# First two masked products split between GpSimd and VectorE, scores masked in PSUM, eight counts in eight adjacent half units

### Which function is being tuned?

```python
h = _layernorm(x) * (1 + cb) + sb                      # x is 4 x 1024 x 128
scores = softmax(h @ Wr + br)                          # 4096 tokens, 64 experts
order = argsort(-scores, axis=0)                       # tokens sorted per expert
sorted_vals = take_along_axis(scores, order, axis=0)
group_score = sorted_vals.reshape(Tq, 64, 64).sum(axis=1)
# the best Tq * 16 groups stay: every score at or above a threshold is kept
fs = where(mask, scores, 0)
fs = fs / (fs.sum(axis=-1, keepdims=True) + 1e-6)
up   = einsum('td,edh->teh', h, Wup) + bup             # 64 experts x 32 hidden
gate = einsum('td,edh->teh', h, Wgate) + bgate
hid  = silu(up) * gate * fs[:, :, None]
out  = einsum('teh,ehd->td', hid, Wdown) + fs @ bdown
x = x + gb * out
```

### What was edited?

GpSimd makes the first two products of the second phase without a mask, after pairs 60 and 61 of the first phase; VectorE applies threshold and mask to them in one operation each. The scores are copied to PSUM before they are masked, and the masks and their remainders are made from the copy in PSUM. The counts stand behind half units 118 to 125. Unit 3 is no longer split. The denominator is taken at k = 3 and k = 6 of the pairs 1 and 3 instead of 6 and 11. Ahead of the routing, a buffer of the exponentials becomes four deep, one of two filler matmuls (`KEEP_BUSY`) goes, and one copy (`keep_y(2)`) moves ahead of two others.

```diff
-SPLIT = tuple(q for q in range(3, UNITS) if q % 2 == 1)
-COUNT_AFTER = (117, 118, 120, 121, 123, 124, 126, 127)
+SPLIT = tuple(q for q in range(5, UNITS) if q % 2 == 1)
+COUNT_AFTER = tuple(range(118, 126))
+FIRST_AFTER = (60, 61)
-KEEP_BUSY = 2
+KEEP_BUSY = 1
...
+                if q in FIRST_AFTER:
+                    i = FIRST_AFTER.index(q)
+                    pool.wait_ge(cmp_done, 1)
+                    pool.wait_ge(scores_dup, 64)
+                    pool.wait_ge(fetched[i], 16)
+                    nc.gpsimd.tensor_tensor(flat(hid_at(i)), flat(back[:, i]), gated[:, 0:2 * CH],
+                                            ALU.mult).then_inc(first_made, 1)
...
             keep_y(0)
+            keep_y(2)
             imaginary(6)
             imaginary(7)
-            keep_y(2)
...
-                if g >= 2:
-                    act.wait_ge(prob_ready, g - 1)
...
-            act.wait_ge(pair_made, UNITS)
...
             def keep_high(c):
                 act.wait_ge(kept_ready, c + 1)
-                nc.scalar.activation(kept[:, CH * c:CH * (c + 1)], gated[:, CH * c:CH * (c + 1)],
+                nc.scalar.activation(kept[:, CH * c:CH * (c + 1)], bank[4 + c % 4],
                                      ACT.Copy).then_inc(kept_hi_ready, 1)
             def into_psum(c):
+                if c >= 4:
+                    act.wait_ge(hid_ready, KT * (c // 2 - 1))
+                    act.wait_ge(kept_lo_ready, c - 3)
                 nc.scalar.copy(bank[4 + c % 4], gated[:, CH * c:CH * (c + 1)]).then_inc(gated_ps, 1)
...
+            for c in range(2):
+                into_psum(c)
             nc.scalar.activation(wdown_hi[:, :, :], odd_down, ACT.Copy).then_inc(wdown_high, 1)
             for c in range(2):
                 keep_high(c)
+            for c in range(2, 4):
                 into_psum(c)
...
             def keep(c):
-                g = gated[:, CH * c:CH * (c + 1)]
-                v.scalar_tensor_tensor(out=g, in0=g, scalar=vth[:, 2:3], in1=g,
+                g = bank[4 + c % 4]
+                dve.wait_ge(gated_ps, c + 1)
+                v.scalar_tensor_tensor(out=g, in0=gated[:, CH * c:CH * (c + 1)], scalar=vth[:, 2:3], in1=g,
                                        op0=ALU.is_ge, op1=ALU.mult).then_inc(kept_ready, 1)
...
-                    factor = wide_ps[n % 2][:, :]
-                    if n == 0 and k < 3:
-                        dve.wait_ge(kept_ready, 2)
-                        factor = gated[:, 0:2 * CH]
-                    else:
-                        dve.wait_ge(gated_ps, 2 * n + 2)
...
+                    if n == 0 and k < 2:
+                        dve.wait_ge(first_made, k + 1)
+                        v.scalar_tensor_tensor(out=flat(hid_at(q)), in0=gated[:, 0:2 * CH], scalar=vth[:, 2:3],
+                                               in1=flat(hid_at(q)), op0=ALU.is_ge,
+                                               op1=ALU.mult).then_inc(hid_ready, 1)
+                        if k == 1:
+                            keep(0)
+                            keep(1)
+                        continue
+                    dve.wait_ge(kept_hi_ready, 2 * n + 2)
+                    v.tensor_tensor(flat(hid_at(q)), flat(product_in(q)), wide_ps[n % 2][:, :],
+                                    ALU.mult).then_inc(hid_ready, 1)
...
-                    if n in (1, 3) and k == 6:
+                    if n in (1, 3) and k == 3:
                         dve.wait_ge(den_rows, (n + 1) // 2)
                         v.tensor_copy(den_sb[:, :], bank[5][0:NCH, :]).then_inc(den_kept, 1)
-                    if n in (1, 3) and k == 11:
+                    if n in (1, 3) and k == 6:
                         dve.wait_ge(den_turned, (n + 1) // 2)
...
-                    if n == 1 and k in (8, 9):
-                        keep(k - 4)
+                    if n == 1 and k in (10, 11):
+                        keep(k - 6)
...
-            keep(0)
-            keep(1)
             for n in range(NPAIR):
                 hidden(n)
...
-                    if n in (1, 3) and k == 7:
+                    if n in (1, 3) and k == 4:
                         pe.wait_ge(den_kept, (n + 1) // 2)
```

More of the change, by code:

```diff
@@ L228, in build @@
         h2lo = put(stage(r_yf), "h2lo", [P, TOK], F32R)
-        logit = put(stage(r_vf), "logit", [P, 2, 8, E])
+        logit = put(stage(r_vf), "logit", [P, AH, 8, E])
         s = stage(r_freq)
@@ L395, in build @@
         kept_ready = sem("kept_ready")
+        first_made = sem("first_made")
+        row_sel_ready = sem("row_sel_ready")
         kept_hi_ready = sem("kept_hi_ready")
@@ L439, in product_at, with hid_at, flat @@
             return (stay[0], stay[1], stay[2])[i // 3][:, i % 3]
+        def hid_at(q):
+            return hid[:, (q + 2) % RING]
+        def flat(view):
+            return view.rearrange("p s c -> p (s c)")
         def product_in(q):
@@ L591, in _ @@
                     pool.wait_ge(down_mm, SPLIT[j - 2] + 1)
-                nc.gpsimd.tensor_tensor(hid_lo[:, j % 2], hid[:, q % RING], hid_hi[:, j % 2].bitcast(F32),
+                nc.gpsimd.tensor_tensor(hid_lo[:, j % 2], hid_at(q), hid_hi[:, j % 2].bitcast(F32),
                                         ALU.subtract).then_inc(low_made, 1)
@@ L733, in exponents @@
                 act.wait_ge(max_ready, g + 1)
-                if g >= 2:
-                    act.wait_ge(prob_ready, g - 1)
                 for j in range(8):
-                    ins = nc.scalar.activation(logit[:, g % 2, j, :], logit_bank[g][:, E * j:E * (j + 1)], ACT.Exp,
+                    ins = nc.scalar.activation(logit[:, g, j, :], logit_bank[g][:, E * j:E * (j + 1)], ACT.Exp,
                                                bias=sm[:, g, 1, j:j + 1], accum_out=sm[:, g, 2, j:j + 1])
@@ L790, in _ @@
                     round_input(2 + ROUND_AFTER.index(q))
-            act.wait_ge(h2_lo, NCH)
-            act.wait_ge(ld_cst, 16)
-            nc.scalar.copy(row_sel[:, :], cst_sb[:, C_ROW:C_ALL])
             act.wait_ge(gate_mm, UNITS)
-            act.wait_ge(pair_made, UNITS)
             act.wait_ge(silu_ready, UNITS)
@@ L829, in round_high @@
                 act.wait_ge(hid_ready, SPLIT[j] + 1)
+                if j == 0:
+                    act.wait_ge(pair_made, UNITS)
                 if j >= 2:
                     act.wait_ge(down_mm, SPLIT[j - 2] + 1)
-                nc.scalar.activation(hid_hi[:, j % 2], hid[:, SPLIT[j] % RING], ACT.Copy).then_inc(high_made, 1)
+                nc.scalar.activation(hid_hi[:, j % 2], hid_at(SPLIT[j]), ACT.Copy).then_inc(high_made, 1)
+            for c in range(2):
+                into_psum(c)
             nc.scalar.activation(wdown_hi[:, :, :], odd_down, ACT.Copy).then_inc(wdown_high, 1)
@@ L836, in _ @@
                 keep_high(c)
+            for c in range(2, 4):
                 into_psum(c)
+            act.wait_ge(h2_lo, NCH)
+            act.wait_ge(ld_cst, 16)
+            nc.scalar.copy(row_sel[:, :], cst_sb[:, C_ROW:C_ALL]).then_inc(row_sel_ready, 1)
             for q in range(UNITS):
@@ L844, in _ @@
                     round_high(SPLIT.index(q))
[L845 to L849, removed]
-                if n == 1 and k in (13, 14):
[L851 to L856, removed]
+                if n == 0 and k in (10, 11):
+                    keep_high(k - 8)
+                if n == 1 and k in (8, 9):
+                    act.wait_ge(den_read, 1)
+                    into_psum(k - 4)
+                if n == 1 and k in (13, 14):
+                    keep_high(k - 9)
+                if n == 2 and k in (2, 3):
+                    into_psum(k + 4)
+                if n == 2 and k in (8, 9):
+                    keep_high(k - 2)
                 if n >= 1 and k == 15:
@@ L1104, in normalise @@
                     ins = v.scalar_tensor_tensor(
-                        out=prob[:, g:HT // P:AH, h, :], in0=logit[:, g % 2, 4 * h:4 * h + 4, :], scalar=1.0 - 2.0 * h,
+                        out=prob[:, g:HT // P:AH, h, :], in0=logit[:, g, 4 * h:4 * h + 4, :], scalar=1.0 - 2.0 * h,
                         in1=sm[:, g, 3, 4 * h:4 * h + 4].unsqueeze(2).broadcast_to([P, 4, E]),
@@ L1296, in keep_low @@
                 dve.wait_ge(kept_hi_ready, c + 1)
-                v.tensor_tensor(part, gated[E:P, CH * c:CH * (c + 1)], part.bitcast(F32),
+                v.tensor_tensor(part, bank[4 + c % 4][E:P, :], part.bitcast(F32),
                                 ALU.subtract).then_inc(kept_lo_ready, 1)
@@ L1322, in hidden @@
                         dve.wait_ge(down_mm, q - RING + 1)
-                    factor = wide_ps[n % 2][:, :]
-                    if n == 0 and k < 3:
-                        dve.wait_ge(kept_ready, 2)
-                        factor = gated[:, 0:2 * CH]
-                    else:
-                        dve.wait_ge(gated_ps, 2 * n + 2)
[L1329 to L1337, removed]
-                    if n in (1, 3) and k == 6:
+                    if n == 0 and k < 2:
```

(27 more changed lines are left out.)

### What does the profiler show before the change?

One profiled execution on the slowest core, in us unless ns is written; L12 is line 12 of the kernel. 1 busy time (PEld: TensorE's weight loads), 2 busy tenths in 40 slices (PEclk: granted clock), 3 DMA queues, 4 the chain that ended last, 5 costly groups with the idle time before them and its releaser, 6 DMA issues.

```text
span 460.9 us, 5148 instructions
## 1 busy us (share of the span) xinstructions
PE 419.8 (91%) x1636; PEld 279.7 (61%) x1636; DVE 402.1 (87%) x785; ACT 260.2 (56%) x398; POOL 260.0 (56%) x123
## 2 busy tenths in 40 slices
PE   2889998999869999999999999988569999999995
PEld 2564457546647777777777777766326565565553
DVE  5996686489989999999999999999999689997772
ACT  4218753233867787788778877775534334442420
POOL 0000218300027998899888988885647765776652
PEclk9989999999959999999999999999969999999998
DMA  8733000000059444444445777400059996991003
GB/s 251 300 111 112 1 0 2 0 1 0 1 142 242 164 183 183 184 183 182 183 182 228 274 266 263 156 0 1 1 186 318 313 313 240 344 333 52 0 1 91
DMA packets 26221, 69.01 MB, mean 150 GB/s; under 512 B 2769, under 2 KB 11601, under 8 KB 25426
## 3 DMA queue, kind: packets, MB, share of 16 engines
q1 hardware_dynamic: 21696, 66.56, 40.4%
q10 hardware_dynamic: 4498, 2.12, 1.6%
HBM read 37.21 MB, written 29.36 MB: 144 GB/s over the span
## 4 chain that ended last, share of the span: by engine, by line
DVE 52%; PE 36%; issue 7%; POOL 2%; ACT 1%; DMA 1%; SPq 0%; DVEq 0%; ACTq 0%; POOLq 0%
PE keys_ps L1703 10%; DVE keys_ps L1159 6%; DVE keys L1163 5%; DVE keys_ps L1160 5%; DVE keys L1162 5%; PE keys_ps L1551 4%; PE keys_ps L1697 3%; DVE keys_ps L1141 3%; PE keys_ps L1699 3%; PE keys_ps L1698 3%; DVE keys L1142 2%; PE keys_ps L1417 2%; POOL hid_lo L592 2%; DVE xn L898 2%; PE wide_ps L1527 2%
## 5 line engine op out<-in xcount | busy, mean ns | idle before, releaser
L576 POOL TENSOR_TENSOR held<-silu,gate 128x1024 f32<-128x1024 f32 x56 | 134.5, 2407 | 31.5 <-ACT gate L784 27.2
L592 POOL TENSOR_TENSOR hid_lo<-hid,hid_hi 128x1024 fp32r<-128x1024 f32 x31 | 73.7, 2383 | 42.0 <-ACT hid_hi L832 42.0
L781 ACT ACTIVATE silu<-wide_ps,cols_sb 128x1024 f32<-128x1024 f32 x64 | 71.6, 1119 | 32.7 <-PE wide_ps L1636 32.7
L784 ACT ACTIVATE gate<-wide_ps,cols_sb 128x1024 f32<-128x1024 f32 x64 | 71.6, 1118 | 17.1 <-PE wide_ps L1636 17.1
L832 ACT ACTIVATE hid_hi<-hid 128x1024 fp32r<-128x1024 f32 x31 | 32.8, 1058 | 71.4 <-DVE hid L1329 67.4
L1703 PE MATMUL keys_ps<-hid,wdown_sb 128*128 128x512 f32 x132 | 64.3, 613 | 7.5 <-DVE hid L1329 7.5
L1329 DVE TENSOR_TENSOR hid<-back,wide_ps 128x1024 f32<-128x1024 f32 x49 | 57.9, 1214 | 9.9 <-issue 7.3
L1634 PE MATMUL wide_ps<-h2hi,wup_hi 128*128 128x512 f32 x128 | 57.2, 447 | 2.1 <-ACT probt L744 2.1
L1634 PE MATMUL wide_ps<-h2hi,wgate_hi 128*128 128x512 f32 x128 | 51.3, 401 | 0.0
L1636 PE MATMUL wide_ps<-h2lo,wup_hi 128*128 128x512 f32 x128 | 51.0, 399 | 0.0
L1635 PE MATMUL wide_ps<-h2hi,wup_lo 128*128 128x512 f32 x128 | 50.9, 398 | 0.0
(11 more groups left out here) (258 smaller groups left out, 839.4 us busy)
## 6 DMA issues: line engine op xcount, KB each, us to landing
spill<-held SPq DMA_DIRECT2D x52, 512.0 KB, 2.6
back<-spill SPq DMA_DIRECT2D x52, 512.0 KB, 4.5
x_sb<-in_x SPq DMA_DIRECT2D x8, 256.0 KB, 5.1
tabi_sb<-in_tabi SPq DMA_DIRECT2D x1, 2048.0 KB, 11.0
gated<-probt SPq DMA_DIRECT2D x4, 512.0 KB, 7.5
out_y<-res ACTq DMA_DIRECT2D x16, 128.0 KB, 2.0
w_raw<-in_wup SPq DMA_DIRECT2D x1, 1024.0 KB, 4.7
w_raw<-in_wgate SPq DMA_DIRECT2D x1, 1024.0 KB, 6.9
```

What stands on the lines that cost most here:

```text
L576: nc.gpsimd.tensor_tensor(product_at(q).rearrange("p s c -> p (s c)"), silu[:, q % 2], gate[:, q % 2], ALU.mult).then_inc(pair_made, 1)
L592: nc.gpsimd.tensor_tensor(hid_lo[:, j % 2], hid[:, q % RING], hid_hi[:, j % 2].bitcast(F32), ALU.subtract).then_inc(low_made, 1)
L781: nc.scalar.activation(silu[:, q % 2], wide_ps[0][:, :], ACT.Silu, bias=cols_sb[:, V_UP + k:V_UP + k + 1]).then_inc(silu_ready, 1)
L784: nc.scalar.activation(gate[:, q % 2], wide_ps[1][:, :], ACT.Identity, bias=cols_sb[:, V_GATE + k:V_GATE + k + 1]).then_inc(gate_kept, 1)
```

### How long did it take before?

| what | value |
|---|---|
| median of 3 runs | 462.08 us (461.94 to 463.24) |
| the profiled execution: time, span | 462.67 us, 460.9 us |
| busy share of PE / DVE / ACT / POOL | 91% / 87% / 56% / 56% |
| the chain that ended last | DVE 52%, PE 36%, issue 7%, POOL 2% |
| mean of a product of GpSimd, L576 (128 x 1024) | 2407 ns, 56 of them |
| mean of a remainder of GpSimd, L592 | 2383 ns, 31 of them |
| mean of a product of VectorE, L1329, one source in PSUM | 1214 ns, 49 of them |
| starts of the compares of the last seven rounds, L1266 | 311.71, 314.40, 317.27, 319.96, 322.84, 325.53, 328.41 us |
| a mask in SBUF, L1290, that starts at 377.03 us | 2.76 us |

### What happened to the run time?

New time over old: 0.9964, so close to no change.

| kernel | median | runs | ratio to before, 95% interval |
|---|---|---|---|
| before | 462.72 us (461.94 to 463.24) | 9 | |
| changed | 461.23 us (459.77 to 461.87) | 9 | 0.9964 (0.9952 to 0.9975) |

The change makes the kernel 0.36% faster, about 1.5 us by the medians. The profiled execution of the changed kernel took 461.73 us, its span 459.9 us (460.9 before). Lines of the page for the changed kernel: the engines, the granted clock in 40 slices, and the chain that ended last.

A forecast was written before the change was run, and what follows sets the result against it. It put the change at the VectorE/GpSimd handover, with TensorE waiting, and at the denominator wait. Minus 2.3, plus 0.4, plus 1.8, minus some tenths made minus 0.3 to 0.8 us: 461.4 us, range 459.2 to 463.3.

The forecast's parts named there:

- The likeliest case: Whole kernel: a time within 0.3% of the kernel before, chance 0.47, against 0.35 for faster and 0.18 for slower.
- Step 1: Count rounds of the threshold: seven equal rounds of about 2.69 us replace alternating 2.69 and 2.87, minus 0.5 us.
- Step 2: End of VectorE's threshold chain: the change takes the threshold out of GpSimd's shadow, minus 0.4 us.
- Step 3: Handover to the second phase: TensorE starts near 333.3, unit 5's low part near 345.6, 3.1 us ahead, some 2.3 surviving.
- Step 4: Denominator rows taken after product 3: unit 21's low part comes late, a 1.8 us stall in pair 1 and again in pair 3.
- Step 5: Pair 1 after the denominator stall: 1.4 us come back, since masks from PSUM no longer wait for GpSimd.
- some tenths: Last term of the sum: an unspecified small gain for pair 2 and for the exponentials' dropped wait.
- The way to the other side: Strongest route to slower: clock falls in gaps between first units and the denominator's second wait stalls too, 463.5 us; slower 0.18.

### Why was the prediction right in its time and wrong in part of its sum?

The time forecast was 461.4 us and 461.23 was measured, within the range. That it is so close is luck. The forecast counted 0.3 to 0.8 us less from a median of 462.08 us over three runs; nine runs gave 462.72, which is 0.64 higher, and the gain was 1.5 us. The two misses cancel. The likeliest case, no change within 0.3%, missed: the kernel became 0.36% faster.

**The main cause.** The 1.5 us come in the main from two small parts ahead of the routing: a filler matmul taken out (0.86 us) and a copy moved forward, which ended a 0.73 us wait of TensorE. Alone, in the kernel before, they gave 1.5 us (461.16 against 462.65 us). With both put back as they were, the changed kernel took 462.37 us, 0.9993 of the kernel before (0.9980 to 1.0006). The rest of the change is a gain and a loss of about the same size. The gain is at the handover from the sort to the second phase. Unit 5, the first of the changed kernel whose product is split into a rounded part and a remainder, started 4.0 us earlier, and still 3.3 earlier with the two small parts put back: the threshold is ready 1.33 us earlier, and two products wait only for their mask while TensorE would stand idle. With the two early products left out the kernel took 465.10 instead of 461.23 us. The loss is the denominator's early wait in pairs 1 and 3: VectorE stood 3.12 us in front of the denominator rows. With that wait moved two products later, and the second one product later, the kernel took 457.16 us, 4.07 us less, of which the profiles show 3.5 in the steps around the waits.

**Step 1: equal count rounds win 0.5 us.** Right. From the second to the last compare it took 16.15 instead of 16.70 us. But the worth of the row of eight counts lies elsewhere: with the counts at their old places the last compare was even 0.74 us earlier, and the kernel took 463.25 us, 2.02 us more, because GpSimd's last product and the remainder of the weights then stood in front of VectorE's first masked products (4.54 instead of 2.48 us).

**Step 2: the threshold leaves GpSimd's shadow, minus 0.4 us.** Wrong. The last 128 x 1 operation still took 0.47 us (0.55 before), and it ended at 331.53, with the GpSimd product of 329.11 to 331.51. The product in front was now the last but one.

**Step 3: TensorE starts near 333.3, unit 5 near 345.6, 3.1 us ahead.** The mechanism is right and the size was low. TensorE started at 333.00 and unit 5 at 344.69, 4.0 us ahead; the first count had come 0.6 us earlier, and product 2 began at 336.34 rather than behind 337.3. 0.67 us were lost again by unit 9, for masks and remainders, against 0.8 forecast. Unit 3, which is no longer split, and the masks in PSUM were not tried alone, so their part in the 4.0 us stays open.

**Step 4: the denominator's wait costs 1.8 us in each of pairs 1 and 3.** Right. With the first wait two products later and the second one later, the steps around them were 1.74 and 1.72 us shorter in the profile. The loss of 2.27 us between units 19 and 21 in the comparison with the kernel before has more in it: four transposes of the denominator moved there, and they cost about 0.55 us at their new place, as they had at the old one.

**Step 5: pair 1 gets 1.4 us back, pair 3 nothing.** Near in the number, in part by luck. 1.56 us came back in pair 1. A mask that took 2.76 us from SBUF takes 0.75 us from PSUM, but about 0.55 of the 1.56 us is the place that the four transposes left, which the forecast did not have; that leaves about 1.0 us, an estimate, for the masks and all else. Pair 3 gave back 0.59 us, of which 0.55 lie in the step that the transposes left.

**The step that failed.** For everything but the handover and the denominator the sum had only "some tenths", for pair 2 and for the exponentials' wait, and it left out the filler matmul and the moved copy. Pair 2 gave 0.03 us and the exponentials' wait under 0.1 us. The filler and the copy stood on the chain of waits of the kernel before, with 0.86 and 0.73 us, and alone they took the kernel before from 462.65 to 461.16 us. In the changed kernel they were worth 1.14 us by the medians: its first count stands behind half unit 118 and came 0.60 us earlier, though the compare ahead of it came 1.51 us earlier. Both stood in the chain that ended last of the kernel before, the filler at 68.61 us and the copy at 78.29.

**The way to the other side.** It named the clock falling between the first units; the granted clock stayed at 1.00 from 329 to 349 us, and TensorE never idled longer than 1.65 us there. It also named a stall at the denominator's second wait. VectorE stood there for 1.11 us in pair 1, and still for 1.05 us in the run at 457.16 us, where the loss was gone; this points to the first wait, but the two were moved together and neither was tried alone.

### What carries over to other kernels?

An engine that feeds another through four buffers must not wait for the engine that it feeds: put the wait for a side result behind the last product that the lead allows, here two products later, and the second wait one later, for 3.5 us in two pairs. When a diff touches several stages, price each line on the chain that ended last, the filler matmul too: here two lines far ahead of the handover were worth as much as the whole change. When two engines contend, ask what stands in front: here moving work of GpSimd behind the first masked products was worth more than the faster rounds.

### What did the runs show of the hardware?

GpSimd and VectorE hold each other up for whole instructions, down to the smallest: a 128 x 1 operation of VectorE with its inputs in SBUF took 0.47, 0.55 or 1.14 us, each time ending within 0.03 us of the end of GpSimd's product. Which one waits is decided by which starts first: a GpSimd product issued behind VectorE's took 3.07 instead of 2.4 us, and two masked products of VectorE, begun 0.11 us behind a GpSimd operation, took 4.54 instead of 2.48 us.

TensorE's slow stretch around 124 to 140 us lies differently in the profiles: the four windows of 4 us have a granted clock of 0.93, 0.50, 0.50, 0.79 before and 0.63, 0.50, 0.50, 0.66 in the changed kernel, while the profile with the later denominator waits, which has the same program up to there as the changed kernel, had 1.00 up to 130 us and began its slow stretch after that. In the changed kernel the nine executions spread over 2.1 us; the fastest (459.77 us) had the highest mean clock (0.995), the slowest (461.87 us) had 0.985. The kernel before shows the same: of 25 further executions the six fastest (462.04 to 462.19 us) had 0.979 to 0.985, and the five slowest (463.75 to 466.15 us) 0.970 to 0.977. By what path the slow stretch reaches the end was not tested.
